# Cross-attention and a top-2 mixture of experts: routing steps placed earlier, fetched rows turned one step later, one rounding copy moved from DVE to ACT

## The edit

- The fourth `h_hi` of units 4 to 7 is made by ACT instead of DVE (DVE keeps it from unit 8 on).
- The inversion of the choices on PE moves from iteration 9 to 8. Of its two factors, the product with the row bases is made by DVE ahead of `spot_of`, no longer by POOL.
- The gates: root, squares, gates and capacity move from steps 13, 15, 16, 17 to 12, 13, 13, 14. `TURN_AT` depends on the last of them: `turn_y` of units 0 to 4 moves from iterations 15, 17, 19, 21, 23 to 12, 14, 16, 18, 20, and that of unit 5 from 25 to 24; units 6 on stay. `combine` follows two steps behind.
- `turn_xe(m)` moves from iteration 4m-6 to 4m-5, and `high_xe(m)`, `low_xe(m)` with it from step 4m-3 to 4m-2.

```diff
-        CHOICE_AT, SECOND_AT, SPOTS_AT, CHUNKS_AT, ROWS_AT, ROOT_AT, GATES_AT, KEPT_AT = 5, 6, 7, 8, 11, 13, 16, 17
-        TANH_AT, SQUARE_AT, PLACE_AT, INVERT_AT = 11, 15, 6, 9
+        CHOICE_AT, SECOND_AT, SPOTS_AT, CHUNKS_AT, ROWS_AT, ROOT_AT, GATES_AT, KEPT_AT = 5, 6, 7, 8, 11, 12, 13, 14
+        TANH_AT, SQUARE_AT, PLACE_AT, INVERT_AT = 11, 13, 6, 8
...
-        DVE_HIGH, DVE_HIGHS_FROM = HCH - 1, 4
+        DVE_HIGH, DVE_HIGHS_FROM = HCH - 1, 8
...
-        XE_TURN_AT = {HCH * m - 6: m for m in SPARSE_UNITS}
+        XE_TURN_AT = {HCH * m - 5: m for m in SPARSE_UNITS}
         XE_HIGH_AT = {n + 3: m for n, m in XE_TURN_AT.items()}
         XE_LOW_AT = {n + 3: m for n, m in XE_TURN_AT.items()}
         COPY_OUT_AT = {HCH * (m + 1) + 2: m for m in range(UNITS - 1)}
...
-            link(nc.gpsimd.tensor_copy(row_base[:], small_i[:, 0:CHOICES]))
+            nc.gpsimd.tensor_copy(row_base[:], small_i[:, 0:CHOICES]).then_inc(ends_set, 1)
+            pool.wait_ge(ends_set, 1)
...
-            nc.gpsimd.tensor_tensor(row_parts[:, 1], in_chunk[:],
-                                    row_base[:].unsqueeze(1).unsqueeze(3)
-                                    .broadcast_to([P, SLOT_CHUNKS, CHOICES, SPARSE]), ALU.mult)\
-                .then_inc(parts_done, 1)
...
-                dve.wait_ge(ends_set, 2)
+                dve.wait_ge(ends_set, 3)
...
                     .then_inc(chunks_done, 1)
+                dve.wait_ge(chunks_done, 1)
+                nc.vector.tensor_tensor(row_parts[:, 1], in_chunk[:],
+                                        row_base[:].unsqueeze(1).unsqueeze(3)
+                                        .broadcast_to([P, SLOT_CHUNKS, CHOICES, SPARSE]), ALU.mult)\
+                    .then_inc(parts_done, 1)
                 dve.wait_ge(spots_set, 1)
                 nc.vector.tensor_tensor(spot_of, spot[:], r_mod[:].unsqueeze(1).broadcast_to([P, P, CHOICES]),
                                         ALU.is_equal).then_inc(spots_done, 1)
```

## The program it belongs to

```python
x = x + xattn(layernorm(x), ctx)        # x (2, 512, 128), ctx (2, 77, 128), 16 heads of 8
x = x + moe(layernorm(x))               # T = 1024 tokens, 8 experts, 2 choices, hidden 512

def moe(x):                             # xt: (1024, 128)
    logits = xt @ Wg
    gates  = softmax(logits)
    idx1, idx2 = first and second choice          # mask1, mask2: one-hot
    w1, w2 = gate1, gate2 over (gate1 + gate2 + 1e-9)
    pos1 = place of the token in its expert's queue (cumsum of mask1)
    pos2 = the same for the second choice, behind all the first ones
    keep1, keep2 = pos1 < C, pos2 < C             # C = 512 places for each expert
    xe[idx, pos] += xt * keep                     # (8, 512, 128)
    h  = gelu(xe @ W1[e] + b1[e])                 # hidden 512
    ye = h @ W2[e] + b2[e]
    return ye[idx1, pos1] * (w1*keep1) + ye[idx2, pos2] * (w2*keep2)
```

## Where the time went without the edit

| what | value |
|---|---|
| time, median of 3 runs | 148.09 us (147.11 to 148.1) |
| the profiled execution | 146.8 us, span 144.6 us |
| PE busy | 125.4 us (87%) |
| DVE busy | 106.4 us (74%) |
| POOL busy | 96.2 us (67%) |
| ACT busy | 90.0 us (62%) |
| granted clock of PE | 0.995 of full |
| PE's waits with a named releaser, in all | the longest single one 2.2 us, on the fetched rows |

### One profiled run, no edit

How to read it: one execution, slowest core, us unless ns; L and a number is a source line. 1 busy time by engine, 2 the same in 40 slices (tenths; PEclk the granted TensorE clock), 3 DMA queues, 4 the chain that set the end, 5 groups by cost and what they waited for, 6 DMA issues and landing times.

```text
span 144.6 us, 2960 instructions
## 1 busy us (share of the span) xinstructions
PE 125.4 (87%) x1053; PEld 95.4 (66%) x1053; DVE 106.4 (74%) x227; ACT 90.0 (62%) x169; POOL 96.2 (67%) x140
## 2 busy tenths in 40 slices
PE   6967779759999998999989938989999999999960
PEld 2335647648787876878758726868777878778730
DVE  1459786979999856828885588879695766758593
ACT  4155425432453569649886947685949779797980
POOL 8657989986796784280086777779947776571350
PEclk9999999999999999999999999999999999999998
DMA  4995003553242413112002133238001000000904
GB/s 88 276 348 173 0 7 73 145 150 113 57 109 77 111 58 92 36 36 77 0 0 73 54 54 43 52 46 46 0 0 36 26 28 26 3 9 25 261 17 133
DMA packets 15789, 10.69 MB, mean 74 GB/s; under 512 B 1456, under 2 KB 14384, under 8 KB 15776
## 3 DMA queue, kind: packets, MB, share of 16 engines
q1 hardware_dynamic: 14464, 8.67, 20.8%
q0 software_dynamic: 1024, 1.49, 7.0%
q10 hardware_dynamic: 288, 0.37, 1.1%
HBM read 7.39 MB, written 3.74 MB: 77 GB/s over the span
## 4 chain that ended last, share of the span: by engine, by line
PE 30%; POOL 28%; DVE 16%; issue 12%; ACT 4%; POOLq 0%; DVEq 0%
POOL w_lo L472 7%; POOL Xb L523 6%; PE score L1044 4%; PE bank L1044 4%; PE bank L1046 4%; PE score L1045 4%; PE score L1046 4%; PE bank L1045 4%; POOL w_hi L469 3%; DVE shifted L773 3%; POOL X L523 3%; POOL xrow L487 2%; DVE mx L762 2%; DVE h_lo L815 2%; PE bank L1283 2%
## 5 line engine op out<-in xcount | busy, mean ns | idle before, releaser
L815 DVE TENSOR_TENSOR h_lo<-score,h_hi 128x512 fp32r<-128x512 f32 x48 | 32.6, 687 | 11.9 <-ACT h_hi L632 11.5
L625 ACT ACTIVATE score<-score,pb 128x512 f32<-128x512 f32 x48 | 31.7, 661 | 13.9 <-PE score L1046 12.8
L611 ACT ACTIVATE probs<-bank 128x512 f32<-128x512 f32 x24 | 13.5, 596 | 23.6 <-PE bank L1115 23.6
L632 ACT ACTIVATE h_hi<-score 128x512 fp32r<-128x512 f32 x41 | 24.5, 599 | 1.3
L472 POOL TENSOR_TENSOR w_lo<-w_raw,w_hi 128x512 fp32r<-128x512 f32 x16 | 20.6, 1286 | 1.3
L543 POOL DMA_INDIRECT mixed_rows<-xn,row_of x16 | 15.9, 991 | 8.3 <-DVE xn L971 4.3
L1044 PE MATMUL bank<-h_hi,w_lo 128*128 128x512 f32 x48 | 19.4, 404 | 1.1 <-DVE h_lo L815 1.1
L1046 PE MATMUL bank<-h_hi,w_hi 128*128 128x512 f32 x48 | 18.9, 394 | 0.0
L1045 PE MATMUL bank<-h_lo,w_hi 128*128 128x512 f32 x48 | 18.8, 392 | 0.0
L1115 PE MATMUL bank<-cst,shifted 128*128 128x128 f32 x96 | 13.5, 277 | 0.7 <-ACT probs L611 0.7
L1044 PE MATMUL score<-x_hi,w_lo 128*128 128x512 f32 x32 | 13.8, 432 | 0.0
(11 more groups left out here) (165 smaller groups left out, 262.0 us busy)
## 6 DMA issues: line engine op xcount, KB each, us to landing
w_raw<-in_w SPq DMA_DIRECT2D x16, 256.0 KB, 2.8
x_rows<-xrow SPq DMA_DIRECT2D x17, 64.0 KB, 1.6
mixed_rows<-y_sb SPq DMA_DIRECT2D x4, 256.0 KB, 5.2
shifted<-mixed_rows SPq DMA_DIRECT2D x4, 256.0 KB, 3.8
X<-in_x SPq DMA_DIRECT2D x2, 256.0 KB, 4.6
mixed_rows<-xn,row_of POOLq DMA_INDIRECT x16, 2.2
out<-X SPq DMA_DIRECT2D x1, 256.0 KB, 2.3
out<-X SPq DMA_DIRECT2D x2, 128.0 KB, 1.8
```

The source lines that it names most:

```text
L625: nc.scalar.activation(score[:, r, :], score[:, r, :], ACT.Gelu, bias=B("b1")[:, at:at + 1]).then_inc(gelu_done, 1)
L632: nc.scalar.activation(h_hi[:, r, :], score[:, r, :], ACT.Copy).then_inc(h_hi_done, 1)
L815: nc.vector.tensor_tensor(h_lo[:, r, :], score[:, r, :], h_hi[:, r, :].bitcast(f32), ALU.subtract).then_inc(h_done, 1)
```

## Timing with the edit

The kernel now needs 3.7% more time.

The changed kernel took 153.06 us (median of 4 runs, 152.34 to 153.94), against 148.09 us before: a ratio of 1.0366 with a 95% interval of 1.0301 to 1.0432. It is slower. The ratio compares the fast runs of the two kernels and is not the quotient of the two medians, which is 1.0336. The profiled execution took 152.34 us, its span is 150.3 us against 144.6.

A forecast was written before the change was run, and what follows sets the result against it. PE was taken to bound the kernel from the index on. Idle of 7.6 us against 1.4 gave 6.2 more; with 2 won and 0.2 for small work, about +4: 152.0 us, between 149.8 and 153.4.

The forecast's parts named there:

- the shift of small work: Small pieces of work moved by the change, outside the named waits: 0.2 us in the forecast's sum.
- The bound: From the row index on, PE bounds the kernel; moving a copy to ACT removes nothing from that path.
- The gap behind the turned output: Before the first fetched step of units 5 to 8: PE idles 2.11 us twice, about 1.68 twice; 7.6 against 1.4 before.
- The wait for the fetched rows: PE reaches the fetched rows when they have landed: of its 2.24 us wait nearly all is won, about 2.
- The inversion: At iteration 8 PE waits about 1.3 us, not 0.67, for POOL's product, done at 74.03; stretch ends some 0.4 us later.
- a way to the other side: DVE and ACT run far enough ahead, only the row wait falls: about 146 us; faster by over 1% had chance 0.07.

## Review

### Why the direction was right, and the loss larger than forecast

The cause of the loss: the change put two pieces of DVE's work on one step in the wrong order. PE turns a finished output and comes in the next instruction to the first matmul of a fetched unit. That needs the low part of the fetched rows, which DVE makes only after it has combined the output that PE has just turned. PE idled 1.86, 1.86, 1.43 and 1.43 us there, 6.6 us in all, against 1.4 us before. With the order on DVE's step reversed and nothing else touched, these waits fell to 1.1 us and the time from 153.06 to 145.2 us.

The step of the forecast that failed is the remainder of its sum. It took 6.2 us of longer gaps, less 2 us of the wait for the fetched rows, and put all else at 0.2 us, "the shift of small work", with nothing for PE's clock. The trace shows in its place 0.9 us at the inversion, 0.4 us at a turned output and, in the profiled execution, 1.6 us of a lower clock. The sum of the forecast is 4.4 us, and it was taken as about 4.

1. *The bound.* The forecast said that PE bounds the kernel from the row index on, and that each wait of PE is lost from the end. Right: the span grew by 5.7 us, and the last `up` starts 5.67 us later (140.31 against 134.64 us).

2. *The gap behind the turned output.* The forecast took 2.11 us for a combined output and 1.68 us for a copied one, by the chain turning, combining, low part. Right: a turning of 0.35 us that starts at 88.70 and a matmul at 91.15 leave 2.10 us; with the copy, 107.71 to 109.73 leaves 1.67 us. But the difference was taken as 7.6 less 1.4, 6.2 us, and this mixed two measures: 7.6 is counted from start to start, 1.4 is idle time that the profile shows, which is shorter (1.86 us of idle time where the starts leave 2.10). In idle time on both sides it is 6.6 less 1.4, 5.2 us; from start to start it is 7.5 less 1.9 (89.12 to 89.98 us less the usual spacing of 0.23, three times), 5.6 us. This term was too large by 0.6 to 1 us.

3. *The wait for the fetched rows.* Forecast: nearly all of its 2.24 us is won. Right: PE came to the rows at 86.86 us and did not wait. The gain was real and was outweighed.

4. *The inversion.* The forecast took a wait of about 1.3 us in place of 0.67 us; it was 1.58 us. Wrong here was that POOL's product would end at 74.03 us as before. It ended at 74.41, and PE went on at 74.55; the last row is from the kernel before:

```profile
72.58 0.42 DVE L922 TENSOR_TENSOR row_parts<-in_chunk,row_base 128x256 bf16<-128x256 bf16 x1
72.93 1.22 DVE L927 TENSOR_TENSOR probs<-spot,r_mod 128x2048 bf16<-128x2048 bf16 x1
...
72.66 1.75 POOL L512 TENSOR_SCALAR row_parts<-in_chunk,token 128x256 bf16<-128x256 bf16 x1 [7.88 <-DVE in_chunk L917]
74.38 0.62 POOL L470 TENSOR_SCALAR w_hi<-w_raw 128x512 fp32r<-128x512 f32 x1
74.55 1.15 PE L1263 MATMUL bank<-row_parts,probs 128*128 128x32 bf16 x16 [1.58 <-POOL row_parts L512]
...
72.47 1.22 DVE L925 TENSOR_TENSOR probs<-spot,r_mod 128x2048 bf16<-128x2048 bf16 x1
```

   POOL starts at 72.66 us in both kernels and takes 1.75 us now and 1.37 us before. DVE's new product pushes its comparison of spots back, from 72.47 to 72.93 us; POOL's product ends 0.26 us behind the comparison's end here (74.15) and ended 0.34 us behind it before (73.69). So its end moved with DVE's instruction, and it did not last a time of its own. That POOL needs 0.62 us for a rounding of twice the elements (74.38 us, also an operation with a scalar) fits this: by an estimate from that row some 0.3 us of the product is its own work. The Trainium skill, "SBUF — State Buffer", section "SBUF: two separate sides", says that a VectorE instruction with two SBUF inputs and a GpSimd instruction that reads SBUF take turns at a pair of ports, and that the one which comes second stands still for the whole instruction. The trace agrees in these ends, but no run here took the overlap away, so the ports as the reason are argued and not shown.

5. *A wait left out.* The turning of unit 1's output waited 0.39 us for the combining of unit 0's, since the gates, the capacity and that combining follow one another on DVE. The forecast had put it at nothing.

6. *The clock.* The forecast counted waits only. After the second wait of 1.86 us PE lost its full clock for a while, which the windows show (us, PE busy (instructions), granted clock, DMA share, GB/s):

```profile
97.90:100.10 2.20, 0.34 (x5) 1.00 0.96 50
100.10:100.90 0.80, 0.80 (x4) 1.00 0.55 26
...
102.00:104.00 2.00, 2.00 (x6) 0.50 0.00 0
...
104.50:106.00 1.50, 1.50 (x9) 1.00 0.00 0
```

   From 100.86 to 104.51 us PE made nine matmuls, 3.65 us; at the spacing of 0.23 us around them nine take 2.07, so this cost about 1.6 us in this execution. With the fourth high part back on DVE, where the four waits stayed, the clock fell behind the same wait; with the fetched rows turned an iteration earlier or the low part first it was full there. That the waits bring the fall is likely by this and not shown, for each kernel has one trace, and the kernel before loses clock too: of seven further executions five had a mean granted clock of 0.969 to 0.980 and took 147.31 to 148.94 us, and two 0.992 and 0.994, with 146.6 and 146.79 us; the four of the changed kernel had 0.964 to 0.973. The profiled one of before, at 0.995, is thus a quick one, and the spans (5.7 us apart) show more of this term than the medians (5.0 us apart).

The sum from the trace: 5.2 us of longer gaps, less 2.2 of the wait for rows, 0.9 at the inversion, 0.4 at the turned output, 1.6 of the clock: 5.9 us, against a span longer by 5.7. The waits alone make 4.3 us, close to the 4.4 of the forecast's sum, but by luck: its overstated gap made up for the small waits that it left out. The main term and its sign were right; beyond the waits the clock is what it was short by.

The forecast named a way to the other side, about 146 us, if DVE and ACT ran far enough ahead that the low part is not held up. That came about with either of two small edits: with the fetched rows turned one iteration earlier the kernel took 144.91 us, with the low part first on its step 145.2 us, both faster than the kernel before (148.15 us).

Moving the fourth high part of four units from DVE to ACT had no part in it that can be measured: with this part alone undone the changed kernel took 152.64 us, and PE's four waits stayed at 6.6 us.

### What to carry to other kernels

Where engines run fixed programs, work that shares a step is a queue: before two schedules are shifted, write down which items land on one step of each engine, in which order, and whether the first of them waits for something that the consumer of the second has only just issued. A shift that removes a visible wait (2.24 us here) can cost more (5.2 us here) by turning a filled interval into an empty one, and the price can be read ahead of time from the same chain in the old trace. When a wait's releaser is given as "issue", look at the timeline of the engine that should have answered.

### What the runs showed of the hardware that was not expected

- The granted clock fell to the lower level (0.50 of 2.4 GHz, so 1.2 GHz) 0.8 us after PE had resumed from an idle stretch of 1.86 us, and came back some 3.5 us later. An idle stretch of the same length 9 us earlier in the same execution did not have this effect. In the kernel before with only the later turning it fell at the end of a wait of 2.35 us; in the changed kernel with the turning undone soon after the wait of 1.59 us at the inversion, while with the order on DVE's step reversed, and in the changed kernel itself, it did not fall behind that wait (1.57 and 1.58 us). With the order reversed the clock was at the lower level from 17 to 23 us instead. What decides whether such a wait is followed by the lower clock stays open.
- POOL's product of 128 x 256 bf16, of which by the estimate above some 0.3 us is its own work, showed 1.37 us in both kernels in which DVE went straight to its comparison of spots, and 1.75 us in those in which DVE made a product first; it ended 0.34 and 0.26 us behind the comparison's end. A piece of POOL's work beside a long operation of DVE on two inputs is not to be sized from its own row alone.
